# Four GpSimd adds in place of five to join the blocks of a unit, and a dense part padded to 128 rows

### Which function is being tuned?

```python
# e: [1024, 39, 16], dense_ctx: [1024, 16], filters f0 [39*39, 128], f1 and f2 [128*39, 128]
x0 = xk = e
for W in (f0, f1, f2):
    z = jnp.einsum('bfd,bgd->bfgd', x0, xk).reshape(b, f * g, d)
    xk = jnp.einsum('bpd,pm->bmd', z, W)
    outs.append(xk)
z = jnp.sum(jnp.concatenate(outs, axis=1), axis=-1)      # [1024, 384]
h = jnp.concatenate([z, dense_ctx], axis=1)              # [1024, 400]
h = jnp.maximum(h @ W_top1 + b_top1, 0.0)                # W_top1: [400, 512]
h = jnp.maximum(h @ W_top2 + b_top2, 0.0)                # W_top2: [512, 256]
y = h @ W_top3
```

### What was edited?

The constant JOINS goes from 5 to 4. GpSimd waits until all four ScalarE blocks and all VectorE sums of the unit are there, adds blocks 2 and 3 to blocks 0 and 1 in one operation of 1024 columns, and then adds block 0 to block 1 (512), the halves (256) and the halves of those (128). The dense tiles get 128 rows; VectorE sets them to zero first, and the load of the weights and the copies of the transposed features wait for that and fill the first 16 rows.

```diff
--- before.py
+++ after.py
@@ -59,7 +59,7 @@
     GB = UG * BLOCKS
     ACTS = len(BY_ACT)
     SUMS = F - BF * ACTS
-    JOINS = 5
+    JOINS = 4
     RING = 3
 
 
@@ -109,7 +109,7 @@
         w2_low = sb("w2_low", [P, F, M], fp32r)
         w3 = sb("w3", [P, F, M])
         wt1 = sb("wt1", [P, 3, H1])
-        wt1_dense = sb("wt1_dense", [DC, H1])
+        wt1_dense = sb("wt1_dense", [P, H1])
         wt2 = sb("wt2", [P, M1, H2])
         wt3 = sb("wt3", [P, M2])
         bt1 = sb("bt1", [P, M1])
@@ -123,7 +123,7 @@
         emb = sb("emb", [P, F, D])
         emb_1 = sb("emb_1", [P, F, D])
         emb_df = sb("emb_df", [P, D, F])
-        dense_T = sb("dense_T", [DC, B])
+        dense_T = sb("dense_T", [P, B])
         pair_a = sb("pair_a", [R1, N])
         pair_b = sb("pair_b", [R1, T1, N])
         prod = sb("prod", [R1, 2, N])
@@ -167,6 +167,7 @@
         ident_ready = sem("ident_ready")
         setup_done = sem("setup_done")
         ones_set = sem("ones_set")
+        zeros_set = sem("zeros_set")
         x0_stored = [[sem(f"x0_stored_{g}_{copy}") for copy in range(2)] for g in range(GRP)]
         pair_a_in = sem("pair_a_in")
         pair_b_in = [sem(f"pair_b_in_{i}") for i in range(len(PARTS))]
@@ -259,7 +260,8 @@
             sp.dma_start(w3[:], AP(tensor=f2.tensor, offset=0,
                                    ap=[[M, P], [M * M, F], [1, M]])).then_inc(filter3_in, 16)
             sp.dma_start(wt1[:], W_top1[0:3 * P, :].rearrange("(k p) n -> p k n", p=P)).then_inc(top_in, 16)
-            sp.dma_start(wt1_dense[:], W_top1[3 * P:3 * P + DC, :]).then_inc(top_in, 16)
+            sp.wait_ge(zeros_set, 1)
+            sp.dma_start(wt1_dense[0:DC, :], W_top1[3 * P:3 * P + DC, :]).then_inc(top_in, 16)
             sp.dma_start(wt2[:], W_top2.rearrange("(k p) n -> p k n", p=P)).then_inc(top_in, 16)
             sp.dma_start(wt3[:], W_top3.rearrange("(k p) n -> p (k n)", p=P),
                          allow_slow_non_contiguous=True).then_inc(top_in, 16)
@@ -405,22 +407,17 @@
                 n = unit(c, g, u)
                 blocks = scaled_y[:, n % RING]
 
-                pool.wait_ge(scaled, ACTS * n + 3)
-                pool.tensor_tensor(blocks[:, 1], blocks[:, 1], blocks[:, 2], ALU.add).then_inc(joined, 1)
-
-                pool.wait_ge(scaled, ACTS * n + 4)
+                pool.wait_ge(scaled, ACTS * (n + 1))
+                pool.wait_ge(summed, SUMS * (n + 1))
+                pool.tensor_tensor(blocks[:, 0:2], blocks[:, 0:2], blocks[:, 2:4], ALU.add).then_inc(joined, 1)
                 pool.wait_ge(joined, JOINS * n + 1)
-                pool.tensor_tensor(blocks[:, 1], blocks[:, 1], blocks[:, 3], ALU.add).then_inc(joined, 1)
-
-                pool.wait_ge(summed, SUMS * (n + 1))
+                pool.tensor_tensor(blocks[:, 1], blocks[:, 0], blocks[:, 1], ALU.add).then_inc(joined, 1)
                 pool.wait_ge(joined, JOINS * n + 2)
-                pool.tensor_tensor(blocks[:, 1], blocks[:, 1], blocks[:, 0], ALU.add).then_inc(joined, 1)
-                pool.wait_ge(joined, JOINS * n + 3)
                 pool.tensor_tensor(blocks[:, 1, 0:2], blocks[:, 1, 0:2], blocks[:, 1, 2:4], ALU.add).then_inc(joined, 1)
                 if UG * g + u == GATHERS_FROM and has_second_next(c):
 
                     gather_waits(c + 2)
-                pool.wait_ge(joined, JOINS * n + 4)
+                pool.wait_ge(joined, JOINS * n + 3)
 
                 wait(pool, cross_summed, UG * (group(c, g) - 1))
                 pool.tensor_tensor(x2T[:, g % 2, u, :], blocks[:, 1, 0, :], blocks[:, 1, 1, :],
@@ -449,6 +446,8 @@
 
         @block.vector
         def _(dve):
+            dve.memset(wt1_dense[:], 0.0).then_inc(zeros_set, 1)
+            dve.memset(dense_T[:], 0.0).then_inc(zeros_set, 1)
             dve.memset(x0R[:, :, F:FB], 1.0).then_inc(ones_set, 1)
 
             dve.wait_ge(ident_ready, 2)
@@ -680,9 +679,10 @@
                         rows_store(c + 1)
 
 
+            act.wait_ge(zeros_set, 2)
             for k in range(2):
                 act.wait_ge(top_summed, k + 1)
-                act.activation(dense_T[:, k * N:(k + 1) * N], p_top[0:DC, :], ACT.Copy).then_inc(top_evac, 1)
+                act.activation(dense_T[0:DC, k * N:(k + 1) * N], p_top[0:DC, :], ACT.Copy).then_inc(top_evac, 1)
 
             act.wait_ge(setup_done, 6)
             act.activation(w1_high[:], f0_sb, ACT.Copy).then_inc(weights_high, 1)
```

### What did one profiled run look like?

One profiled execution on the slowest core, in us unless ns is written; L12 is line 12 of the kernel. 1 busy time (PEld: TensorE's weight loads), 2 busy tenths in 40 slices (PEclk: granted clock), 3 DMA queues, 4 the chain that ended last, 5 costly groups with the idle time before them and its releaser, 6 DMA issues.

```text
span 1355.5 us, 21387 instructions
## 1 busy us (share of the span) xinstructions
PE 1268.2 (94%) x5816; PEld 999.5 (74%) x5816; DVE 1186.0 (87%) x3485; ACT 860.9 (64%) x2765; POOL 1051.4 (78%) x958
## 2 busy tenths in 40 slices
PE   0089999999999999999999999999999999999997
PEld 0067777887778777787778877787777877788786
DVE  1289999889998899978998899988999889988991
ACT  1147777558665677657775576656776577765772
POOL 7778788886888868887788868888688886654562
PEclk9999999999999999999999999999999999999999
DMA  9642322113221241213221132212421132211000
GB/s 250 151 105 59 66 64 64 61 53 59 64 64 39 63 82 59 61 36 67 64 65 54 49 70 64 65 39 57 88 60 53 44 64 65 62 50 47 12 1 0
DMA packets 135633, 86.17 MB, mean 64 GB/s; under 512 B 107750, under 2 KB 116304, under 8 KB 135434
## 3 DMA queue, kind: packets, MB, share of 16 engines
q1 hardware_dynamic: 124360, 79.66, 21.7%
q0 software_dynamic: 9984, 2.58, 2.3%
q10 hardware_dynamic: 1168, 2.56, 0.6%
HBM read 77.09 MB, written 10.79 MB: 65 GB/s over the span
## 4 chain that ended last, share of the span: by engine, by line
PE 39%; DVE 39%; issue 12%; ACT 4%; POOL 3%; SPq 1%; DMA 1%; DVEq 0%; POOLq 0%
DVE scaled_y L541 28%; PE p_y L836 9%; PE p_y L838 8%; PE p_y L837 8%; PE p_top L753 5%; DVE prod_low L501 5%; DVE prod L492 5%; POOL emb L399 3%; ACT scaled_y L614 2%; PE p_cross L742 1%; PE p_x L814 1%; PE p_x L816 1%; PE p_x L815 1%; ACT x_diag L623 1%; PE p_top L777 1%
## 5 line engine op out<-in xcount | busy, mean ns | idle before, releaser
L541 DVE SCALAR_TENSOR_TENSOR scaled_y<-p_y,x0R,scaled_y 128x128 f32<-128x128 f32 x2944 | 803.8, 340 | 82.1 <-PE p_y L838 68.5
L614 ACT ACTIVATE scaled_y<-p_y,x0R 128x128 f32<-128x128 f32 x2048 | 582.6, 378 | 188.7 <-PE p_y L838 179.8
L836 PE MATMUL p_y<-w_high,x_high 128*128 128x512 f32 (+1 forms) x1280 | 551.4, 431 | 12.9 <-DVE scaled_y L541 8.8
L838 PE MATMUL p_y<-w_high,x_low 128*128 128x512 f32 (+1 forms) x1280 | 498.7, 390 | 0.0
L837 PE MATMUL p_y<-w_low,x_high 128*128 128x512 f32 (+1 forms) x1280 | 498.7, 390 | 0.0
L399 POOL DMA_INDIRECT emb<-in_tbl,ids_sb x273 | 282.6, 1035 | 79.0 <-issue 68.8
L836 PEld LDWEIGHTS p_y<-w_high,x_high 128*128 128x128 f32 x1280 | 240.8, 188 | 122.2 <-DVE scaled_y L541 62.5
L592 ACT ACTIVATE prod_high<-prod 117x512 fp32r<-117x512 f32 x224 | 143.5, 640 | 233.2 <-DVE prod L492 228.2
L838 PEld LDWEIGHTS p_y<-w_high,x_low 128*128 128x128 f32 x1280 | 240.8, 188 | 53.0
L837 PEld LDWEIGHTS p_y<-w_low,x_high 128*128 128x128 f32 x1280 | 242.0, 189 | 44.4
L417 POOL TENSOR_TENSOR scaled_y<-scaled_y 128x512 f32<-128x512 f32 x128 | 192.8, 1507 | 44.0 <-DVE scaled_y L541 31.1
(11 more groups left out here) (50 smaller groups left out, 680.6 us busy)
## 6 DMA issues: line engine op xcount, KB each, us to landing
pair_b<-x_twice SPq DMA_DIRECT2D x64, 702.0 KB
pair_a<-x_twice SPq DMA_DIRECT2D x32, 234.0 KB
pair_b<-x_twice SPq DMA_DIRECT2D x32, 234.0 KB
x_twice<-emb SPq DMA_DIRECT2D x64, 78.0 KB, 4.0
emb<-in_tbl,ids_sb POOLq DMA_INDIRECT x273
x_rows<-emb_df ACTq DMA_DIRECT2D x8, 312.0 KB, 3.5
x0R<-x_rows SPq DMA_DIRECT2D x16, 156.0 KB, 6.2
f_fg<-in_L_rec_f SPq DMA_DIRECT2D x2, 760.5 KB
```

Source lines behind the costliest of these rows:

```text
L541: dve.scalar_tensor_tensor(total, p_y[k % YBANKS][:, i * P:(i + 1) * P], x0R[:, UG * g + u, f:f + 1], total, ALU.mult, ALU.add).then_inc(s ...
L614: last = act.activation(scaled_y[:, n % RING, a, i, :], p_y[k % YBANKS][:, i * P:(i + 1) * P], ACT.Copy, scale=x0R[:, UG * g + u, BF * b + ...
L836: pe.matmul(bank, x1_high[:, g % 2, columns], high, start=True, stop=False)
L838: pe.matmul(bank, x1_low[:, g % 2, columns], high, start=False, stop=True).then_inc(y_ready, 1)
```

### How long did it take before?

| | |
|---|---|
| median of 3 runs | 1362.09 us (1359.98 to 1363.49) |
| the profiled execution | 1357.34 us, span 1355.5 us |
| mean granted TensorE clock | 0.997 |
| TensorE matmul (PE) busy | 1268.2 us, 94% |
| TensorE weight load (PEld) | 999.5 us, 74% |
| VectorE (DVE) | 1186.0 us, 87% |
| GpSimd (POOL) | 1051.4 us, 78% |
| ScalarE (ACT) | 860.9 us, 64% |
| chain that ended last | PE 39%, DVE 39%, issue 12%, ACT 4%, POOL 3% |

### What was expected?

TensorE was taken to bound the kernel. The terms summed as 1362.1 - 8.4 (padding, loop) - 1.2 (padding, end) + 2.3 (last join) + 2 (products' waits) = about 1357 us, in 8 of 10 cases 1344 to 1373.

### What happened to the run time?

Run time went up by 2.6%.

The kernel takes 1395.94 us (1395.41 to 1397.36, 4 runs) against 1361.28 us before in the same measurement: 34.7 us slower, ratio 1.0255, 95% interval 1.0237 to 1.0272. The forecast was 1357 us.

What follows compares the result with a forecast made beforehand.

Steps and rivals of the forecast that it cites:

- TensorE bounds the loop: In the loop, TensorE's layer-two matmul waited for VectorE only 12.9 us in all, while VectorE waited longer for TensorE.
- Padding saves 8.4 us in the loop and 1.2 us at the end, and its two memsets cost nothing: 128 rows throughout save about 0.3 us for each of 28 loop parts; the memsets run while the filters load.
- The 1024-column add takes 2.3 us, and the last unit's join ends 2.3 us later: On GpSimd, 4.9 us remain after a unit's last VectorE sum instead of 2.6; only the last unit pays, +2.3 us.
- In the loop nobody needs the join so soon: Inside the loop, the later end of GpSimd's adds costs nothing, as no engine needs the result so soon.
- The products' waits cost TensorE 2 us more, as the adds inside the unit go and VectorE often gets in ahead of the new one: VectorE products beside GpSimd: one hold of 2.3 us replaces two of 1.26; +2 us at TensorE.
- The other side: 1375 us, if products meet the adds at random, wait 55 us more in all, and a third of that reaches TensorE: VectorE products' mean wait grows from about 0.26 to 0.38 us over 448 operations; chance of a slower kernel 0.24.

### Why was the prediction wrong?

The main cause: behind the last sum of each unit GpSimd now works 2.4 us without a break. A VectorE product (a layer-one instruction with two inputs in SBUF, 0.68 us when undisturbed) that comes in this time, or up to 0.5 us ahead of it during a gather, waits until the end and takes up to 3.5 us; VectorE then frees its PSUM banks too late, and TensorE stands still. With the padding alone and the five old adds the kernel took 1352.75 us and TensorE waited 13.8 us ahead of layer two; with the new join as well 1395.94 us and 59.2 us. The 45 us more of wait account for the 43 us of time.

The steps in turn:

- *TensorE bounds the loop.* It did, and that made each stop of it count in full.
- *Padding saves 8.4 us in the loop and 1.2 us at the end, and its two memsets cost nothing.* With the padding alone the kernel was 7.4 us faster (1352.75 against 1360.19 us), not 9.6. In the two traces the stretch from the first matmul of layer two to the last is 8.0 us shorter (1242.7 against 1250.7 us), and at the end the four parts of the first dense layer took 1.25 us less from first matmul to last (3.45 against 4.70 us). The start came 2.0 us later (first matmul of layer two at 78.6 against 76.6 us), although VectorE's first product began at the same time (61.5 and 61.4 us), well behind the memsets; why the start was later stays open. So the mechanism was right, and both sizes nearly so. The Trainium skill says in "TensorEngine Tiling (Array Packing)", section Key Properties, that changing the tiling mode drains the TensorE. If a matmul of 16 rows among those of 128 rows counts as such a change, it pays each time, and the trace agrees with that: distances of 0.31, 0.42 and 0.32 us around the 16-row matmul became 0.22 or 0.23 us with 128 rows.
- *The 1024-column add takes 2.3 us, and the last unit's join ends 2.3 us later.* The add took 2.34 us there, and the chain behind the last sum 5.0 us instead of 2.6 (1366.71 to 1371.72 against 1329.16 to 1331.76 us): right.
- *In the loop nobody needs the join so soon.* Right: in the waits of the kernel after, TensorE stood for `x2T` once, 3.7 us, at the end.
- *The products' waits cost TensorE 2 us more, as the adds inside the unit go and VectorE often gets in ahead of the new one.* This is the step that failed. The term measured 45 us. The waits' sum was judged well: it rose from 80 us with the padding alone to 97 us. But a sum was the wrong thing to look at. With the padding alone the waits were spread thin, 95 of 448 products took between 1.0 and 1.96 us and none more; now 37 took 2 us or more, all at two of the 14 product places of a group. VectorE did get in ahead, or met no add, at the other twelve, where the means are now 0.68 to 0.83 us. At these two it had a block or two of sums to do first, came 0.95 us or more behind the unit's last sum, and found the long add running or due next.
- *The other side: 1375 us, if products meet the adds at random, wait 55 us more in all, and a third of that reaches TensorE.* The right mechanism with the wrong law. VectorE's waits grew by only 17 us, and TensorE's by 45. It didn't count that one long wait costs TensorE more than two short ones of the same sum.

That a break of GpSimd decides was shown by two runs that differ in one wait. With two adds of 512 columns in place of the one of 1024 and a semaphore wait between them the kernel took 1364.73 us; without that wait, the same adds took it to 1395.67 us, the longest product went from 2.26 to 3.44 us and TensorE's wait from 26.9 to 55.7 us. The first of these runs also clears the later end of the join: its join took longer than the new one, 5.28 against 5.01 us for the last unit, in a kernel 31 us faster. The remaining 12 us between 1352.75 and 1364.73 us go with the place of the adds, all behind the unit's end instead of two of them inside it; no run took that part further. With the three gathers moved out from in front of the long add the kernel stayed at 1396.46 us: 38 products of 2.0 to 2.4 us, and TensorE's wait at 58.6 us.

The Trainium skill, "SBUF — State Buffer", section SBUF: two separate sides, calls the interface that VectorE and GpSimd share an exclusive lock and says that a VectorE instruction with two SBUF inputs and a GpSimd instruction that reads SBUF take it for the whole instruction. The traces agree for the adds: in the kernel after, each of the 55 products over 0.9 us ended 0.54 to 0.56 us behind the end of a GpSimd instruction.

### What carries over to other kernels?

Where VectorE works on two SBUF inputs beside GpSimd, weigh GpSimd's work by its longest stretch without a break and by where that meets VectorE, not by its sum or the number of instructions. Set the stretch against the time that the buffers between the engines last. Fewer and longer GpSimd instructions can save GpSimd time (14 us here) and cost the bounding engine three times that. A semaphore wait between two GpSimd adds that don't depend on each other can be worth keeping, above all where they queue behind a gather: here it was worth 31 us.

### What did the runs show of the hardware that had not been expected?

- A gap of 0.08 us or more between two GpSimd adds, behind a semaphore wait, let a waiting VectorE product in every time. Where the wait between two adds of 512 columns was left out, the records of the two overlap by 0.04 to 0.07 us, and it depended on what stood ahead: with a gather 0.01 to 0.02 us ahead of the first add the product was passed over in 29 of 29 cases, and where GpSimd had stood still for over 1.4 us it got in between in 11 of 11. Why is not shown.
- A gather alone does not hold a product off, though the add behind it can. In the kernel after, 80 products started during a gather. Of 28 that had 0.51 us of it left or less and the long add directly behind (0.04 us at most), the 14 that started as the unit's last sum was ending took 0.68 us, and the add was recorded 0.8 us or more longer; the 14 that started 0.95 us or more behind that sum, when the add's waits were over, took 3.3 to 3.5 us. The other 52 took 0.72 us at most, with up to 0.94 us of the gather left. The other way round, from 80 us on: a gather that began while a product ran was recorded at 1.24 us in the median (84 of them, up to 1.49 us), one during which a product started at 0.94 to 0.96 us (66), as without any product (101).
- After some of the stops TensorE's granted clock fell. In the kernel after it stood still for 2.38 us up to 412.30 us, the granted clock of the stretch from 410 to 415 us is 0.73, so part of it at the lower of the two levels, and the next matmuls follow each other every 0.43 us instead of 0.23 until 415.45 us. The windows (us of the stretch, busy us and count of TensorE, its weight load, VectorE, ScalarE, GpSimd, then the granted clock, DMA share, GB/s):

```profile
410.00:415.00 5.00, 2.70 (x6) 2.16 (x7) 5.00 (x14) 2.09 (x7) 4.62 (x5) 0.73 0.08 21
415.00:420.00 5.00, 5.00 (x22) 4.09 (x21) 4.93 (x16) 3.57 (x11) 4.35 (x4) 0.93 0.35 128
```

The kernel with the gathers between took as long at a mean granted clock of 0.996 as the kernel after at 0.986, so the clock isn't what made the difference.
